# Identity matmuls put into TensorE's waits between attention and the output projection

**Trace summary.** One profiled execution on the slowest core, in us unless ns is written; L12 is line 12 of the kernel. 1 busy time (PEld: TensorE's weight loads), 2 busy tenths in 40 slices (PEclk: granted clock), 3 DMA queues, 4 the chain that ended last, 5 costly groups with the idle time before them and its releaser, 6 DMA issues.

```text
span 1022.1 us, 15336 instructions; the slowest of 8 cores (1018.9 to 1022.1 us)
## 1 busy us (share of the span) xinstructions
PE 970.9 (95%) x6072; PEld 739.2 (72%) x6072; DVE 389.4 (38%) x690; ACT 476.3 (47%) x818; POOL 346.2 (34%) x307
## 2 busy tenths in 40 slices
PE   3968999999998889999999999999999999999998
PEld 2843344444442577898899899889889889989896
DVE  4578677778771267311120211111121121121214
ACT  4520777677768444643343343444344344333422
POOL 5520511111111342343453444434434344344410
PEclk9985799999999899999999999999999999999999
DMA  6148023213300120033214223222321321322000
GB/s 200 52 118 180 5 41 61 53 26 65 82 28 2 52 62 1 11 124 124 74 50 125 84 65 100 94 93 62 114 84 52 124 83 44 123 93 73 1 1 21
DMA packets 41374, 72.77 MB, mean 71 GB/s; under 512 B 5686, under 2 KB 10998, under 8 KB 41303
## 3 DMA queue, kind: packets, MB, share of 16 engines
q1 hardware_dynamic: 41303, 71.78, 24.8%
HBM read 67.11 MB, written 4.46 MB: 70 GB/s over the span
## 4 chain that ended last, share of the span: by engine, by line
PE 62%; DVE 3%; ACT 1%; issue 1%; ACTq 0%; DVEq 0%
PE bank L1482 30%; PE bank L1469 13%; PE bank L1507 4%; PE bank L1543 4%; PE bank L1149 2%; PE bank L1533 1%; PE bank L1519 1%; PE bank L1530 1%; PE bank L1753 1%; PE bank L1520 1%; PE bank L1531 1%; ACT mid_xT_hi L1028 0%; DVE mid_xT_lo L1081 0%; DVE X L1089 0%; PE bank L1137 0%
## 5 line engine op out<-in xcount | busy, mean ns | idle before, releaser
L747 DVE TENSOR_REDUCE att_max<-bank 128x1 f32<-128x640 f32 (+7 forms) x176 | 176.2, 1027 | 48.9 <-PE bank L787 46.1
L710 ACT ACTIVATE att_exp<-bank 128x512 f32<-128x512 f32 x288 | 161.5, 598 | 61.4 <-PE bank L808 57.3
L1482 PE MATMUL bank<-l_w_second,l_xT 128*128 128x512 f32 (+1 forms) x768 | 165.7, 369 | 0.0
L1482 PE MATMUL bank<-l_w_first,l_xT 128*128 128x512 f32 (+1 forms) x768 | 164.6, 368 | 0.0
L1288 ACT ACTIVATE l_prior_keys_values<-bank 128x512 f32<-128x512 f32 x96 | 57.5, 599 | 209.0 <-PE bank L1482 208.9
L947 POOL TENSOR_TENSOR l_w_first<-l_w_raw,l_w_first 128x512 fp32r<-128x512 f32 (+1 forms) x85 | 109.9, 1303 | 128.1 <-ACT l_w_first L940 128.1
L947 POOL TENSOR_TENSOR l_w_second<-l_w_raw,l_w_second 128x512 fp32r<-128x512 f32 x80 | 104.6, 1317 | 137.8 <-ACT l_w_second L940 137.8
L1482 PEld LDWEIGHTS bank<-l_w_first,l_xT 128*128 128x128 f32 x768 | 129.4, 189 | 21.8 <-issue 0.3
L1482 PEld LDWEIGHTS bank<-l_w_second,l_xT 128*128 128x128 f32 x768 | 129.1, 188 | 21.9
L1360 DVE TENSOR_TENSOR l_prior_keys_values<-l_prior_keys_values,l_k_scales 128x256 f32<-128x256 f32 x96 | 55.0, 574 | 235.9 <-ACT l_prior_keys_values L1288 235.9
L784 PE MATMUL bank<-att_KT,att_QT 96*128 96x512 bf16 (+3 forms) x384 | 108.8, 364 | 11.0 <-PEq L220 7.5
(11 more groups left out here) (215 smaller groups left out, 1167.7 us busy)
## 6 DMA issues: line engine op xcount, KB each, us to landing
l_w_raw<-in_L_weights SPq DMA_DIRECT2D x160, 256.0 KB, 2.9
l_decays<-in_decays SPq DMA_DIRECT2D x16, 512.0 KB, 4.4
query_parts<-att_exp SPq DMA_DIRECT2D x24, 128.0 KB, 2.4
att_QT<-query_parts SPq DMA_DIRECT2D x7, 384.0 KB, 6.0
att_exp<-in_L_attn_qkv SPq DMA_DIRECT2D x7, 256.0 KB, 8.1
att_QT<-query_parts SPq DMA_DIRECT2D x7, 256.0 KB, 6.1
att_QT<-query_parts SPq DMA_DIRECT2D x9, 128.0 KB, 9.2
X<-in_x SPq DMA_DIRECT2D x4, 256.0 KB, 4.5
```

The source lines that it names most:

```text
L710: nc.scalar.activation(E[:, U % RING, j, :], score_bank(i), ACT.Exp, scale=SCALE).then_inc(e_ready, 1)
L747: dve.tensor_reduce(mx[:, g % 2, heads[0]:heads[-1] + 1, q], columns(slot, q, len(heads), step), AX_X, ALU.max).then_inc(s_read, 1)
L1482: mm = pe.matmul(bank[:, width * m:width * (m + 1)], x[:, c, P * t:P * (t + 1)], weight[:, KV + c, at:at + width], start=(k == 0), stop=(k ...
```

**Timings so far.**

| what | value |
|---|---|
| time, median of 3 runs | 1024.23 us (1024.15 to 1024.7) |
| profiled execution: its own time | 1023.71 us |
| profiled execution: span of the slowest core (core 2) | 1022.1 us |
| spans of cores 0 to 7 | 1020.6, 1020.6, 1022.1, 1019.2, 1020.2, 1020.0, 1020.0, 1018.9 us |
| mean granted TensorE clock, cores 0 to 7 | 0.974, 0.974, 0.972, 0.974, 0.974, 0.974, 0.975, 0.978 |
| granted clock from 346 to 350 us, cores 0 to 7 | 0.86, 0.87, 0.50, 0.79, 0.70, 0.68, 0.71, 1.00 |
| TensorE matmul busy, share of the span | 970.9 us, 95% |

**Task.**

```python
scores = jnp.einsum('bqhd,bkhd->bhqk', xq, xk) / math.sqrt(HEAD_DIM)
probs = jax.nn.softmax(jnp.where(causal[None, None], scores, -jnp.inf), axis=-1)
out = jnp.einsum('bhqk,bkhd->bqhd', probs, xv).reshape(b, s, N_HEADS * HEAD_DIM)
x = x + out @ Wo
x = x + _L0_ffn_ref(_layernorm(x), L0_ffn_kernel, L0_ffn_bias)
x = x + _L1_attn_ref(_layernorm(x), ...)      # linear attention, 32 heads of 128
x = x + _L1_ffn_ref(_layernorm(x), ...)
```

**Change tried.**

`keep_busy` issues `count` matmuls of the 128x128 identity with itself into a bank whose contents nobody reads. The helper was there before. The change calls it in four places of TensorE's program: 2 matmuls ahead of the wait for the last unit's values, 2 ahead of the wait for the last group's copy, 3 behind the last group's transposes, and 2 behind the first two tiles' transposes of the next block.

```diff
+        spare = ps_s[1 - IN_S[("back", GROUPS - 1)] % 2][:, 0, :]
+
...
                     if event[0] == "values":
+                        if event[1] == ALL - 1:
+                            pe.wait_ge(s_read, IN_S[("back", GROUPS - 2)] + 1)
+                            keep_busy(pe, spare, ident_f, 2)
                         times_v(event[1])
                     if event[0] == "back":
                         g = event[1]
+                        if g == GROUPS - 1:
+                            keep_busy(pe, spare, ident_f, 2)
                         pe.wait_ge(kept, 2 * g + 2)
                         for q in range(TILES):
...
                         mm.then_inc(s_ready, 1)
+                        if g == GROUPS - 1:
+                            keep_busy(pe, spare, ident_f, 3)
...
         transpose(0)
         transpose(1)
+        keep_busy(pe, ps_z[0], ident_f, 2)
         for u in range(U):
             pe.wait_ge(lo_done, u + 1)
```

**Forecast.** TensorE was taken as the bound, its chain of waits nearly all matmuls. Removing the low clock's 2.44 us, with filling adding nothing, gave 1024.2 - 2.5 = 1021.7 us; range 1020.8 to 1024.4 us.

**Outcome.** Run time stayed within half a per cent, down by 0.27%.

The kernel after takes 1021.8 us (median of 11 runs; before 1024.39 us, 11 runs beside it). The ratio is 0.9973, 95% interval 0.9964 to 0.9983, so the change gains 0.17 to 0.36%, or about 2.6 us. In some executions one die shows a lower granted clock and the time is some per cent longer; the one among these 11 (1092.24 us) counts in the median of 11, and beyond that such executions count in no ratio, median or mean of this document.

A forecast was written before the change was run, and what follows sets the result against it.

The forecast's parts named there:

- the low clock's price: From last values to third tile's transposes: 11.72 us on core 2 against 9.28 us on core 7, so 2.44 us lost.
- the other engines' waits stay: TensorE's four waits of 1.09, 0.79, 1.45 and 0.55 us, ended by other engines or the block's end, were to remain.
- the filling fits into the waits: Nine identity matmuls in TensorE's four waits were to add nothing to the path: 0.55, 0.55, 0.83 and 0.55 us.
- The mis-sized term: Duration of one identity matmul in the filling, put at 0.28 us at most from those already in the kernel.
- 0.3 us on the last two matmuls: Case where the clock still falls on some core: last two identity matmuls overrun their wait by 0.3 us, kernel about 1024.5 us.
- 2 of 3.9 us of idling filled: Filling all four waits was to leave no stretch with as little work as the one after which the clock fell.
- the slowest core gains what the falls cost: Core 2's span was to go from 1022.1 to 1019.7 us; gain near 2.4 us, up to 3 us in other executions.

**Why the prediction was right.**

The main cause of the measured 2.6 us is TensorE's granted clock. Before the change it fell from 2.4 to 1.2 GHz on seven of eight cores while TensorE waited at the end of attention, and the first tile's matmuls for the output projection (Wo), the work that then bounds the kernel, ran slowly: twelve of them took 5.29 us on the slowest core and 3.06 us after the change. From the last attention values to the third tile's transposes the eight cores of the profiled execution took 11.19 us on average before and 9.20 us after, and none fell. With the same number of filling instructions, but 8 columns in place of 128, three of eight cores fell and the kernel took 1023.77 us: that something is issued in the waits does not hold the clock by itself. It is worth about half of the gain of a mean core (0.9 of 1.8 us), and the full-width matmul work is worth the rest.

- The size held. The prediction took the low clock's price from two cores of one trace, 11.72 us with the fall and 9.28 us without, and forecast 2.4 us for the slowest core, up to 3 us in other executions, and 1021.7 us as the time. That core's stretch shrank by 2.48 us, and the median is 1021.8 us, 2.6 us below before. Its span shrank by 2.9 us; the other 0.4 us is an earlier start of the stretch, 338.83 in place of 339.22 us, which differs between executions in any case.
- That the other engines' waits stay. The prediction said so, and they do: each wait is ended by the same engine, and with the clock at 1.00 throughout the stretch takes 9.28 us before and 9.19 to 9.24 us after. This 0.04 to 0.09 us is what the filling brings with the clock at full level, and with only the calls behind the last transposes and in the next block it isn't there (9.25 to 9.31 us).
- That the filling fits into the waits. It does, but less loosely than said. The prediction took one row of 275 ns (the median; the longest was 356 ns) for a whole call, "at most" 0.28 us, and gave 0.55, 0.55, 0.83 and 0.55 us; each call is recorded as two instructions, and the four places took 0.71, 0.71, 0.83 and 0.61 us. The second leaves nothing of its wait of 0.79 us. The mis-sized term was harmless here; one call more in that place was not tried. The prediction also put 0.3 us on the last two matmuls, should they run at the half clock; its own 0.55 us doubled, against the wait of 0.55 us, would make that 0.55 us. No run shows this case with full-width matmuls. With 8 columns, a core at the half clock took 2.49 us from the next block's first transposes to the first matmul for Wo, as long as core 5 of the kernel before without any filling.
- That 2 of 3.9 us of idling filled is what holds the clock. The prediction counted all four places together and didn't ask which of them mattered; the time did not depend on it, the explanation does. With only the two calls around the block's end (waits of 1.45 us and up to 0.96 us) no core fell and the ratio is 0.9973, that of the whole change; with only the two calls ahead of them two cores fell and the ratio is 0.9991, its interval up to 1.0001, though a mean core gained 1.2 us. So the first two places help as well, but beside the last two they are not seen to be needed. On core 5 of the kernel before the clock fell at about 338 us, ahead of the places of the last two calls, where these can't have helped. Such a fall wasn't seen with the last two calls alone, in eight profiled cores; that it can't happen isn't shown.
- That the slowest core gains what the falls cost. The metric is the slowest of eight, and a fall hits a core by chance, so removing the falls also narrows the spread. The mean core gained 1.8 us (1020.5 to 1018.7 us), the slowest 2.6 us (1022.8 to 1020.2 us), over 28 and 10 executions from two sets of runs whose medians of the kernel before differ by 0.25 us. The prediction got there by the slowest core alone and did not see this. That its 2.4 us was so near is partly luck: that core had lost a middling amount in the one profiled execution, 2.4 us of 1.6 to 3.3.

One rival stays apart from the change: falls further on. Cores 0 and 1 before lost about another 1.5 us each, core 0 by a fall near 995 us and core 1 by one near 368 us, in stretches that the change doesn't touch. On core 0 there was no wait ahead of it: TensorE was busy for all of the 5 us from 990, towards the end with 16 recorded matmuls of a single column (from 992.16 to 994.06 us) and then with the identity matmuls that the kernel already had. Its busy time and granted clock there, in the columns named above:

```profile
990.00:995.00 5.00, 5.00 (x39) 4.79 (x38) 1.33 (x3) 3.56 (x5) 0.00 (x0) 1.00 0.00 0
995.00:1000.00 5.00, 4.99 (x18) 3.84 (x17) 2.63 (x10) 1.02 (x2) 0.00 (x0) 0.66 0.00 0
```

Core 1 fell behind a wait. Timeline of TensorE on core 1 before:

```profile
366.15 1.17 PE L1149 MATMUL bank<-wo_hi,mid_xT_hi 128*128 128x512 f32 x4 [1.80 <-DVE X L1089]
367.15 1.57 PE L1149 MATMUL bank<-wo_hi,mid_xT_lo 128*128 128x512 f32 x4
368.52 1.91 PE L1149 MATMUL bank<-wo_lo,mid_xT_hi 128*128 128x512 f32 x4
```

and on core 1 after:

```profile
366.12 1.17 PE L1159 MATMUL bank<-wo_hi,mid_xT_hi 128*128 128x512 f32 x4 [1.81 <-DVE X L1098]
367.13 1.08 PE L1159 MATMUL bank<-wo_hi,mid_xT_lo 128*128 128x512 f32 x4
368.05 1.08 PE L1159 MATMUL bank<-wo_lo,mid_xT_hi 128*128 128x512 f32 x4
```

The wait is the same, 1.80 and 1.81 us; in one execution the clock fell behind it, in the other it didn't. No core of the profile after had such a fall, but one, two, three and four cores had one in the profiles of four kernels that differ from it only in the filling. So their absence after is luck of one execution. It flatters the comparison of the two profiles by 0.4 us a core (671.6 against 671.2 us), and nothing suggests that it does so for the medians, which go over ten executions and more.

**What to carry to other kernels.**

Where TensorE waits briefly several times and then becomes the bound, compare the same stretch on all cores, and on cores whose granted clock differs: the difference is the price of the fall, free of any model, and nearly all that filling can give back. Fill with real matmuls, at full width, into waits that another engine ends, sized by the duration of a whole call in a trace and not of one recorded row. (Row counts give it away: the 25 calls that the kernel already had are recorded as x50.) Try the waits nearest to the bound work first; here two of four places, 5 of 9 calls, did all that could be measured.

**What the runs showed of the hardware.**

- No long wait is needed for the fall. The longest of the four is 1.45 us, and with the filling in the first two places the waits of 1.45 and 0.96 us, with 0.45 us left of the first, still let the clock fall on two of eight cores. Near 995 us it fell on core 0 with TensorE busy for all of the 5 us before. The Trainium skill (TensorE: Matmul & The Clock Gate, "HAM oscillation") tells of a kernel in which the clock fell in gaps between bursts of matmuls, each longer than any here; in this kernel several short gaps with little work between them were enough.
- The profile can show TensorE busy ahead of a fall: with 8 columns a matmul it counts as busy 1.85 and 1.41 of 2 us in the two stretches ahead of the fall on core 6.
- The fall has no fixed place: in one execution of the kernel before it started anywhere from 338 to 345 us on seven cores, and not at all on the eighth.
- When a core comes to the stretch under study varies by more than a fall in it costs. With only the calls ahead of the last values and of the last copy, core 7 reached the last values at 340.75 us and core 1 at 336.81 us, by the same code. The clock rose later on core 7:

```profile
105.00:115.00 10.00, 7.61 (x29) 3.62 (x30) 5.66 (x7) 7.69 (x14) 9.70 (x9) 0.50 0.02 6
115.00:120.00 5.00, 4.97 (x30) 2.15 (x29) 3.69 (x5) 3.50 (x7) 1.22 (x2) 0.84 0.00 0
```

than on core 1:

```profile
105.00:115.00 10.00, 9.92 (x49) 4.67 (x47) 7.77 (x9) 7.82 (x13) 7.89 (x8) 0.65 0.01 2
115.00:120.00 5.00, 4.97 (x44) 2.36 (x40) 3.01 (x4) 3.36 (x6) 0.58 (x1) 1.00 0.00 0
```

The clock reached its full level about 4.6 us later on core 7 (at 116.6 against 112.0 us, estimated from the shares of 1.00 and 0.50 in these rows), which at half the speed is worth at most 2.3 us of the 3.9 us; 1.1 us was there before, at the same instruction at 102.30 and 101.22 us, and the cause of the rest stays open. A spread of this size is left in the kernel after, whose cores reach the last values at 334.68 to 338.83 us; the most that a core lost at the end of attention was 3.3 us.
